# Interleaving the rows of the replicated split keys and queries in a decoder layer

### Which function is being tuned?

```python
def reference(x, ctx_2048, ...):                 # x 8 x 256 x 256, ctx 8 x 1601 x 256
    x = x + attn(layernorm(x), ...)              # sliding window, 16 heads of 128
    x = x + xattn(layernorm(x), ctx_2048, ...)   # 1344 text keys and 257 image keys, 16 heads of 16
    x = x + ffn(layernorm(x), ...)               # 8 experts, the best 2 of them
# in xattn
q = rms_norm(linear(x, q_w, q_b), norm_q_w).reshape(B, L, 16, 16)
k = rms_norm(linear(ctx_txt, k_w, k_b), norm_k_w).reshape(B, -1, 16, 16)
scores = jnp.einsum('bqhd,bkhd->bhqk', q, k) * scale
probs = jax.nn.softmax(scores, axis=-1)          # text and image keys each have their own softmax
```

### Which lines change?

Row number 16 x part + dimension becomes row number 7 x dimension + part, on both sides of the matmul. Each copy then writes 16 partitions that lie seven apart, and each write into `qparts` puts elements seven apart (14 bytes) where they were adjacent. Sizes, counts, order and waits are the same, and the matmuls read the same ranges of rows.

```diff
-        qpart = qparts[:, :, :, 0:KROWS].rearrange("p u h (i d) -> p u h i d", d=XD)
+        qpart = qparts[:, :, :, 0:KROWS].rearrange("p u h (d i) -> p u h i d", d=XD)
...
                     for i, (pk, _) in enumerate(PARTS):
-                        sp.dma_start(KS[half][XD * i:XD * (i + 1), r, :, :], kp[64 * r:64 * r + 64, pk, half, :]).then_inc(ks_loaded[g], 16)
+                        sp.dma_start(KS[half][i:KROWS:NPART, r, :, :], kp[64 * r:64 * r + 64, pk, half, :]).then_inc(ks_loaded[g], 16)
```

### What did one profiled run look like?

How to read it: one execution, slowest core, us unless ns; L and a number is a source line. 1 busy time by engine, 2 the same in 40 slices (tenths; PEclk the granted TensorE clock), 3 DMA queues, 4 the chain that set the end, 5 groups by cost and what they waited for, 6 DMA issues and landing times.

```text
span 264.6 us, 5729 instructions; the slowest of 8 cores (259.1 to 264.6 us)
## 1 busy us (share of the span) xinstructions
PE 237.5 (90%) x2312; PEld 173.4 (66%) x2312; DVE 153.4 (58%) x359; ACT 129.1 (49%) x255; POOL 68.7 (26%) x101
## 2 busy tenths in 40 slices
PE   1589999998889985888969999999999999999995
PEld 1167656467778863655646676666666655999995
DVE  0433238543878256389748877888888014276445
ACT  3022421375895344015644877757666851664230
POOL 6000230035042040003032991002749100019200
PEclk9999999999999999799986999999999999999999
DMA  6899891000000599999947254000033400000001
GB/s 147 216 345 254 223 264 52 1 1 0 2 0 1 105 122 121 123 121 124 128 67 229 83 159 123 2 2 0 6 119 117 126 4 0 0 2 0 2 0 40
DMA packets 18720, 22.71 MB, mean 86 GB/s; under 512 B 2339, under 2 KB 15332, under 8 KB 18694
## 3 DMA queue, kind: packets, MB, share of 16 engines
q1 hardware_dynamic: 18694, 22.35, 39.6%
HBM read 16.24 MB, written 0.26 MB: 62 GB/s over the span
## 4 chain that ended last, share of the span: by engine, by line
PE 74%; DVE 12%; issue 4%; ACT 3%; DMA 3%; POOL 1%; SPq 1%; DVEq 0%; ACTq 0%
PE psum L554 13%; PE psum L749 12%; PE psum L708 9%; PE psum L731 8%; PE psum L667 7%; PE psum L559 7%; PE psum L647 4%; DVE xmax L1109 4%; DMA X<-in_x 3%; PE psum L578 3%; PE psum L637 2%; DVE ks_wq L1070 2%; PE psum L627 1%; ACT PX L918 1%; DVE PA L1023 1%
## 5 line engine op out<-in xcount | busy, mean ns | idle before, releaser
L1109 DVE TENSOR_REDUCE xmax<-psum 128x1 f32<-128x448 f32 (+1 forms) x128 | 68.5, 570 | 22.4 <-PE psum L708 21.6
L918 ACT ACTIVATE PX<-psum 128x1024 f32<-128x1024 f32 (+1 forms) x56 | 53.7, 962 | 25.7 <-PE psum L731 25.1
L1271 POOL TENSOR_TENSOR w3p<-w,w3p 128x512 fp32r<-128x512 f32 (+1 forms) x30 | 31.8, 1096 | 29.6 <-ACT w3p L936 29.2
L749 PE MATMUL psum<-PX,Vc 128*17 128x128 f32 (+1 forms) x896 | 36.7, 281 | 3.1 <-issue 2.1
L667 PE MATMUL psum<-ks_made 128*128 128x512 f32 (+2 forms) x56 | 26.5, 632 | 4.1 <-DMA ks_made<-in_wT_v 3.6
L749 PEld LDWEIGHTS psum<-PX,Vc 128*17 128x17 f32 (+1 forms) x896 | 20.3, 98 | 14.5 <-issue 10.3
L554 PE MATMUL psum<-XT,w3p 128*128 128x256 f32 x192 | 24.2, 283 | 0.3 <-issue 0.3
L554 PEld LDWEIGHTS psum<-XT,w3p 128*128 128x128 f32 x192 | 23.4, 191 | 0.8 <-issue 0.8
L708 PE MATMUL psum<-ks_wq,QS 112*128 112x448 bf16 x64 | 20.8, 355 | 0.1
L708 PE MATMUL psum<-ks_made,QS 112*128 112x448 bf16 x64 | 18.4, 338 | 1.6 <-ACT QS L905 0.8
L559 PE MATMUL psum<-XT,ks_wq 128*128 128x256 f32 x80 | 18.7, 380 | 0.0
(11 more groups left out here) (156 smaller groups left out, 354.1 us busy)
## 6 DMA issues: line engine op xcount, KB each, us to landing
ks_made<-kp SPq DMA_DIRECT2D x14, 200.1 KB, 9.9
ks_wq<-kp SPq DMA_DIRECT2D x14, 200.1 KB, 21.8
ks_wq<-in_L_attn_Wq SPq DMA_DIRECT2D x4, 512.0 KB, 9.9
wo<-in_L_attn_Wo SPq DMA_DIRECT2D x1, 2048.0 KB, 15.5
w<-in_L_ffn_Wg SPq DMA_DIRECT2D x8, 256.0 KB, 2.8
w<-in_L_ffn_Wu SPq DMA_DIRECT2D x8, 256.0 KB, 3.1
w<-in_L_ffn_Wd SPq DMA_DIRECT2D x8, 256.0 KB, 4.1
ctxk<-in_ctx SPq DMA_DIRECT2D x1, 768.0 KB, 10.9
```

The costliest lines, as they stand in the source:

```text
L749: mm = pe.matmul(OBv[32 * h:32 * h + VW, v // (MIX + 1), (g % 2) * P:(g % 2 + 1) * P], Vc[0:kn, v, GH * g + h, :], PX[0:kn, s % XP_RING, k ...
L918: act.activation(PX[0:kn, s % XP_RING, 0:nt, :], psum[0:kn, b:b + nt, :], ACT.Exp, scale=float(XD) ** -0.5).then_inc(done, 1)
L1109: dve.tensor_reduce(xmax[:, ph, h, w, i:i + 1], src[:, 0:MAX_CHUNKS[c][1]], X_AXIS, ALU.max).then_inc(done, 1)
L1271: ins = pool.tensor_tensor(w3p[ex][:, 1, j, f, :], w3[:, ex % W_RAW, j, f, :], w3p[ex][:, 0, j, f, :].bitcast(F32), ALU.subtract)
```

### What were the times without the change?

| What | Value |
|---|---|
| median of 3 runs | 266.37 us (265.24 to 266.45) |
| the profiled execution | 266.39 us, span of the slowest core 264.6 us (cores 259.1 to 264.6 us) |
| PE, DVE, ACT, POOL busy | 237.5, 153.4, 129.1, 68.7 us |
| chain that ended last | PE 74%, DVE 12%, issue 4%, ACT 3%, DMA 3% |
| KS copies (14 into each half) | 200.1 KB each, median 9.9 and 21.8 us from issue to landing |
| DMA queues "instruction" | 18 packets of 0.29 MB in all, and 8 of 0.07 MB |

### What did the forecast say?

The kernel was taken to be bound by TensorE, with the copies holding the DMA. 266.4 - 1.4 (stall and clock, mostly lost to core 1) + 0.3 (query writes) gave about 265.3 us, 8 chances in 10 for 262.7 to 267.0 us.

### What happened to the run time?

The changed kernel took 275.98 us (median of 4 runs, 274.89 to 289.87), the kernel before 265.81 us in the same comparison. The kernel before took 265.2 to 269.4 us over three comparisons, so kernels are compared here by ratio within one comparison, by the spans of their cores and by their traces. The forecast was 265.3 us, a small gain.

A forecast was written before the change was run, and what follows sets the result against it.

The forecast's parts named there:

- query writes 14 bytes apart: First queries: a cast of 0.29 us could take half as long again, with its neighbours adding 0.3 us on the path.
- The copies would run at some 200 GB/s: Key copies, spread over 112 partitions: some 200 GB/s instead of 122, 28 us instead of about 52, ending near 112 us.
- a 2.1 us stall of TensorE near 137 us: Core 4, until 137.84 us: TensorE's instructions read as late behind the copies; an earlier end of the copies saves 2.1 us.
- the low clock after it: Core 4, after the stall: granted clock 0.57 of full speed for 7 us; an earlier end of the copies saves 1.5 us.
- Core 1, the second-slowest core: Ends at 264.4 us without the stall, late from start-up loads; most of 3.6 us is lost to it, 1.4 us counted.
- its doubt: Core 1's lateness might vary between runs; otherwise most of the 3.6 us gain on core 4 is lost to core 1.
- The way to the slower side: Earlier weight loads delay TensorE's instructions elsewhere; a 2.1 us stall also hits core 1: 268.8 us; slower by over 0.5%: 0.14.

### Why was the prediction wrong?

The prediction was a small gain, from 266.4 to 265.3 us; the kernel became 3.7% slower. Two steps failed. The cost of the query writes 14 bytes apart was put at 0.3 us and came out at 5.8 us. And earlier expert weights were given no cost through GpSimd, where they cost 4.7 us.

**The main cause.** Two costs of like size, neither of them on the DMA. The first is the stride. Elements of the query parts written 14 bytes apart make VectorE's and ScalarE's writes 2.3 to 3.6 times as long (a cast 0.29 to 0.68 us, ScalarE's copy into two slots 0.63 to 2.25 us). That cost 2.9 us at the first tile of queries, where TensorE waits for ScalarE's last copy (3.42 us idle instead of 0.45), and about 2.9 us at the second, where VectorE's maxima queue up behind the writes. The second cost is a meeting of two engines, 4.7 us. The faster copies let the expert weights land early, GpSimd converts them at 140 to 152 us, and each step of VectorE that has its operands in SBUF takes 0.8 to 1.2 us longer beside it, near the length of one GpSimd instruction (1.27 us; the cast went from 0.68 to 1.63 us). Against these stand 1.2 us won before the second tile. 2.9 + 2.9 + 4.7 - 1.2 = 9.3 us by the medians of the stages, beside 8.3 us between the cores' median spans and 9.8 us by the ratio of the measured times, which are of the slowest core. With the full change and GpSimd held back until the query parts are written the kernel took 1.018 of the time before instead of 1.037. With the copies alone changed it took 1.009, and with the same hold 0.984.

**The copies would run at some 200 GB/s: right.** They ran at 206 GB/s, and with the copies changed alone at 207. They took some 28 us, as forecast, but ran at full rate only from about 90 us and so were over near 119 us, not 112. The weights left at 123.4 us, when the self-attention's output had been read. In the Trainium skill, "SBUF — State Buffer", section "Door 1: The DMA port swizzle", the speed of a transfer depends on how many of 16 ports its partitions reach: counted in its table, 16 adjacent partitions, from the first, reach 4, and 16 partitions seven apart reach 14 or 15. The trace agrees in direction; no run here tells this cause from another.

**An earlier end of the copies takes away a 2.1 us stall of TensorE near 137 us, and the low clock after it: both went, the reason is not shown.** With the copies changed alone and GpSimd held back, the granted clock was 1.00 from 112 to 154 us, where it had been 0.57 for 7 us on core 4. From the first transpose of the maxima to the last of the query parts the four cores with the stall took 40.8 to 42.4 us in the kernel before, the other four 38.0 to 38.3 us; with the copies alone and GpSimd held back all eight took 38.0 us. So stall and clock were worth 2.8 to 4.4 us (2.1 us and 0.7 to 2.3 us), beside the 3.6 us of the prediction (2.1 and 1.5). The stall is also absent when only the query writes are changed, where the copies were as slow as before and TensorE reached that place some 3 us later. And on core 4 the DMA engines moved nothing from 136.0 to 137.5 us, while TensorE still waited (135.75 to 137.84 us). What the trace does show there is a packet of 8 KB in the queue "instruction" from 135.88 to 136.48 us. Counted from the first transpose of the maxima, this packet started after 17.6 to 17.8 us on the four cores with the stall, where TensorE stopped after 17.3 to 17.6 us, and after 15.3 to 15.8 us on the four without. That speaks for instructions arriving late. The trace doesn't say which engine the packet was for, and no run changed it alone; the reason stays open.

**Core 1, the second-slowest core, keeps most of the gain from counting: wrong.** The lateness of core 1 in the one trace was not its own. In 15 later runs of the kernel before, the slowest core was core 1 twice, and core 0, 2, 3, 4, 6 or 7 in the others. The prediction had named this as its doubt. With the copies alone changed and GpSimd held back all cores ended between 258.5 and 260.5 us and the kernel gained 1.6%, about 4.4 us, where 1.4 us had been allowed.

**Query writes 14 bytes apart cost half as much again, 0.3 us: the term that was mis-sized.** It was taken for the first tile's casts only. Measured were 2.9 us at the first tile, mostly ScalarE's three copies (1.5 to 4.25 us), and 2.9 us at the second, for which the prediction had no term. The trace before already showed how tight both places were: TensorE waited 0.45 us for ScalarE's last copy at the first tile, and at the second the maxima follow the writes on the same engine, without a gap.

**The way to the slower side was weight loads that hold up TensorE's instructions: a wrong mechanism for a right trigger.** Earlier weights did do the harm, but through GpSimd. Before, GpSimd sat idle for 8.9 us until the weights landed and began at 144.1 us on core 4, 1.6 us after VectorE's last write of the second tile. That idle time had kept the two engines apart. The Trainium skill, "SBUF — State Buffer", section "SBUF: two separate sides", describes it as an exclusive lock on a port pair which VectorE and GpSimd share, held for a whole instruction. The trace agrees for instructions with operands in SBUF: with the copies alone changed VectorE's four steps took 1.24 to 1.44 us each instead of 0.29 to 0.43 us, beside GpSimd instructions of 1.3 to 1.7 us, and maxima read from PSUM stayed at 0.63 us or less.

### What carries over to other kernels?

An engine that waits for a transfer is kept out of the way by that wait. Before making the transfer faster, look at what the engine will start on then, and which engine it will run beside; with the faster copies alone, a single wait on the right semaphore turned 1.0088 of the time before into 0.9837. A layout has two writers, here DMA and engines: price the layout's strides on every instruction that writes it, on each engine and for each tile, by the chain that follows the write, and not by the first cast alone.

### What did the runs show of the hardware that was not expected?

- bf16 elements written 7 apart (14 bytes): VectorE's cast of 256 elements 0.29 to 0.68 us, its subtraction with reads and writes so spaced 0.43 to 1.17 us, with only a read so spaced 0.43 to 0.57 us; ScalarE's copy of 256 elements, reads and writes so spaced, 0.41 to 1.20 us. The order matters: two neighbours written one after the other cost about as much as one (1.05 us for 512 elements, against 2.25).
- VectorE beside a busy GpSimd: each step with SBUF operands took 0.8 to 1.2 us more (casts 0.29 to 1.24 us adjacent, 0.68 to 1.63 us strided). GpSimd was slowed less: its subtraction of 1.27 us took up to 1.78 us, its cast of 1.46 us up to 1.81 us.
- Copies within SBUF of 200 KB from 64 partitions into 16: 122 GB/s into adjacent partitions, 206 GB/s into partitions seven apart.
